# Loading, normalising and quantising in another order where a convolution stage hands over to attention

## The edit

The three q, k, v weight loads get a semaphore of their own and are issued first; then the rows of sequences 0 to 2, then the six other constants. ScalarE splits the weights on the weights' semaphore, normalises sequences 0 and 1, and only then waits for the constants. Normalising sequences 2 and 3 moves from the end of steps 1 and 2 to early in these steps. `silu_norm` of the last sequence moves in step 1 from ahead of the reading out of q and k to behind the Newton step, and its GpSimd part `inv_std(1)` behind the scaling of q and k. The quantiser's six slots move from steps 0 to 5 to steps 4 to 9.

```diff
-    def load(self, sp):
+    def load_weights(self, sp):
         sp.sem_inc(self.arena_free, 1)
         for i, name in enumerate(("WqT", "WkT", "WvT")):
-            sp.dma_start(self.qkv_w_raw[:, :, i * D:(i + 1) * D], self.a[name]).then_inc(self.consts_in, 16)
+            sp.dma_start(self.qkv_w_raw[:, :, i * D:(i + 1) * D], self.a[name]).then_inc(self.qkv_in, 16)
+
+    def load(self, sp):
         sp.dma_start(self.m_rep, self.a["m_rep"]).then_inc(self.consts_in, 16)
...
     def scalar(self, act):
-        act.wait_ge(self.consts_in, 16 * 9)
+        act.wait_ge(self.qkv_in, 16 * 3)
+        act.activation(self.qkv_w[0], self.qkv_w_raw, ACT.Copy).then_inc(self.qkv_w_hi, 1)
+
+    def exponents(self, act):
+        act.wait_ge(self.consts_in, 16 * 6)
         act.activation(self.m_exp, self.m_rep, ACT.Sigmoid).then_inc(self.m_steps, 1)
-        act.activation(self.qkv_w[0], self.qkv_w_raw, ACT.Copy).then_inc(self.qkv_w_hi, 1)
...
         conv.dead_weights(sp, 1)
-        prep.load(sp)
+        prep.load_weights(sp)
         for n in range(3):
             conv.stored(sp, n)
             token_rows(sp, h[:, n], dram["h"][n], h_in[n])
+        prep.load(sp)
         conv.dead_weights(sp, 2)
         quant.load(sp)
...
                 conv.sigmoid_z(act, B - 1)
+            if 0 < s < 3:
+                normalise(s + 1)
...
-            if 0 < s and s + 1 < B:
+            if 3 <= s and s + 1 < B:
                 normalise(s + 1)
 
         for n in range(2):
             normalise(n)
+        prep.exponents(act)
         conv.sigmoid_gate(act, B - 1)
         steps(run)
...
-            if s < 2:
-                conv.inv_std(pool, s, B - 1)
+            if s == 0:
+                conv.inv_std(pool, 0, B - 1)
             if has(1):
...
                                    ).then_inc(qkn_ready, 1)
+            if s == 1:
+                conv.inv_std(pool, 1, B - 1)
...
-            if s < 6:
-                quant.gpsimd(pool, s)
+            if 4 <= s < 10:
+                quant.gpsimd(pool, s - 4)
...
-            if s == 1:
-                conv.silu_norm(dve, B - 1)
             if s == 2:
                 conv.shift(dve, B - 1)
...
                 dve.scalar_tensor_tensor(inv, nr[:], 1.5, inv, ALU.add, ALU.mult).then_inc(inv_ready, 1)
+            if s == 1:
+                conv.silu_norm(dve, B - 1)
...
-            if s < 6:
-                quant.vector(dve, s)
+            if 4 <= s < 10:
+                quant.vector(dve, s - 4)
```

More of the change, by code:

```diff
@@ L125, in __init__ @@
         self.arena_free, self.set, self.built, self.m_steps = sem("arena_free"), sem("a_set"), sem("a_built"), sem("m_steps")
+        self.qkv_in = sem("qkv_in")
         self.qkv_w_hi, self.qkv_w_lo = sem("qkv_w_hi"), sem("qkv_w_lo")
-    def load(self, sp):
+    def load_weights(self, sp):
         sp.sem_inc(self.arena_free, 1)
         for i, name in enumerate(("WqT", "WkT", "WvT")):
-            sp.dma_start(self.qkv_w_raw[:, :, i * D:(i + 1) * D], self.a[name]).then_inc(self.consts_in, 16)
+            sp.dma_start(self.qkv_w_raw[:, :, i * D:(i + 1) * D], self.a[name]).then_inc(self.qkv_in, 16)
+    def load(self, sp):
         sp.dma_start(self.m_rep, self.a["m_rep"]).then_inc(self.consts_in, 16)
@@ L823, in _ @@
         prep.gpsimd(pool)
-        pool.wait_ge(prep.consts_in, 16 * 9)
+        pool.wait_ge(prep.consts_in, 16 * 6)
         def run(s, par, has):
@@ L867, in _ @@
         conv.take_last(dve, B - 1)
-        dve.wait_ge(prep.consts_in, 16 * 9)
+        dve.wait_ge(prep.consts_in, 16 * 6)
         dve.wait_ge(prep.m_steps, 3 + CH)
@@ L961, in _ @@
         pe.wait_ge(prep.built, 3)
-        pe.wait_ge(prep.consts_in, 16 * 9)
+        pe.wait_ge(prep.consts_in, 16 * 6)
         def transposes(dst, src, done):
```

## The computation

```python
# 1. two strided convolutions, gated, normalised, SiLU: (32, 750, 256) -> (32, 375, 256)
z = conv1(x) * sigmoid(adp * conv2(x))
h = silu(layernorm(z) * gamma + beta)
# 2. attention without softmax, 16 heads of 16 features
xn = layernorm(h)
q, k, v = l2norm(xn @ Wq + bq), l2norm(xn @ Wk + bk), xn @ Wv + bv
h = h + ((q @ k.T) / 375 ** sigmoid(m)) @ v @ Wo + bo
# 3. FFN with 4-bit block-quantised weights and 16-bit quantised activations
h = h + ffn(layernorm(h), quantised(w_gate), quantised(w_up), quantised(w_down))
```

## Baseline

| | before |
|---|---|
| median of 3 runs | 2240.2 us (2240.11 to 2241.75) |
| the profiled execution: its own time, its span | 2237.83 us, 2236.1 us |
| PE / DVE / ACT / POOL busy over the span | 96% / 77% / 43% / 38% |
| last convolution product ends | 928.2 us |
| PE busy of 20 us, at 920, 940, 960, 980, 1000 us | 13.99, 11.10, 17.05, 19.16, 19.37 us |
| granted TensorE clock in these stretches | 0.84, 0.73, 0.91, 1.00, 1.00 |
| one attention step later on (transposes at 1036.72, then 1049.75 us) | 13.0 us |

### One profiled run, no edit

One profiled execution on the slowest core, in us unless ns is written; L12 is line 12 of the kernel. 1 busy time (PEld: TensorE's weight loads), 2 busy tenths in 40 slices (PEclk: granted clock), 3 DMA queues, 4 the chain that ended last, 5 costly groups with the idle time before them and its releaser, 6 DMA issues. The chain is left out here.

```text
span 2236.1 us, 28900 instructions
## 1 busy us (share of the span) xinstructions
PE 2149.9 (96%) x10868; PEld 1800.7 (81%) x10868; DVE 1730.8 (77%) x2406; ACT 969.4 (43%) x1217; POOL 850.6 (38%) x903
## 2 busy tenths in 40 slices
PE   7999999999999999789999997899999989997999
PEld 4777777777777777678888886788878868887999
DVE  8766666666666666798888885677789989997776
ACT  4211111111111111246556554677489976655554
POOL 2433333333333333264444442222233323223554
PEclk9999999999999999999999998999999999998999
DMA  4111111111111111412232222576647768768983
GB/s 138 54 42 42 42 42 42 42 42 42 42 42 42 42 42 35 122 46 84 87 101 84 84 91 92 191 254 250 240 168 287 283 251 306 279 245 303 309 304 106
DMA packets 88942, 298.35 MB, mean 133 GB/s; under 512 B 10562, under 2 KB 50754, under 8 KB 77282
## 3 DMA queue, kind: packets, MB, share of 16 engines
q1 hardware_dynamic: 88384, 296.22, 38.2%
q10 hardware_dynamic: 418, 0.26, 0.0%
HBM read 159.74 MB, written 136.70 MB: 133 GB/s over the span
## 5 line engine op out<-in xcount | busy, mean ns | idle before, releaser
L586 PE MATMUL bank<-conv_w,s_part 128*125 128x512 f32 x3840 | 894.5, 395 | 5.4 <-DVE s_part L536 4.5
L586 PEld LDWEIGHTS bank<-conv_w,s_part 128*125 128x125 f32 x3840 | 711.8, 185 | 188.1 <-DVE s_part L536 5.8
L1515 PE MATMUL ffn_pair<-x_part,gu_w 128*128 128x500 f32 x2592 | 594.7, 391 | 21.0 <-ACT ui L1324 8.8
L1515 PEld LDWEIGHTS ffn_pair<-x_part,gu_w 128*128 128x128 f32 x2592 | 488.5, 189 | 127.2 <-ACT ui L1324 9.6
L439 POOL TENSOR_TENSOR stream<-x_raw 128x252 f32<-128x252 f32 x320 | 220.6, 721 | 388.2 <-DVE s_part L536 352.7
L1371 POOL TENSOR_TENSOR x_part<-x_full,x_part 128x1000 fp32r<-128x1000 f32 x70 | 181.0, 2585 | 389.5 <-ACT x_full L1304 369.3
L390 ACT ACTIVATE s_part<-stream 128x1260 fp32r<-128x1260 f32 x64 | 80.4, 1257 | 419.6 <-PE bank L586 399.9
L536 DVE TENSOR_TENSOR s_part<-stream,s_part 128x1260 fp32r<-128x1260 f32 x64 | 94.1, 1471 | 193.8 <-ACT s_part L390 193.8
L1673 PE MATMUL down_bank<-down_w,o_part 128*125 128x256 f32 x1728 | 205.1, 281 | 14.5 <-DVE o_part L1661 14.5
L1673 PEld LDWEIGHTS down_bank<-down_w,o_part 128*125 128x125 f32 x1728 | 204.9, 187 | 14.9 <-DVE o_part L1661 14.9
L980 PE MATMUL bank<-qkv_w,xnT 128*125 128x256 f32 (+1 forms) x1152 | 214.7, 345 | 0.0
(11 more groups left out here) (183 smaller groups left out, 2799.5 us busy)
## 6 DMA issues: line engine op xcount, KB each, us to landing
g_dram<-g SPq DMA_DIRECT2D x24, 1500.0 KB, 5.8
g<-g_dram SPq DMA_DIRECT2D x24, 1500.0 KB, 6.3
o_dram<-g SPq DMA_DIRECT2D x21, 1500.0 KB, 5.9
x_raw<-in_xT SPq DMA_DIRECT2D x128, 187.5 KB, 2.5
h_dram<-h SPq DMA_DIRECT2D x64, 336.0 KB
h_rows<-h_dram SPq DMA_DIRECT2D x64, 336.0 KB
gs_dram<-gs SPq DMA_DIRECT2D x24, 750.0 KB, 3.9
gs_rows<-gs_dram SPq DMA_DIRECT2D x24, 750.0 KB, 7.4
```

What stands on the lines that cost most here:

```text
L586: mm = pe.matmul(conv_bank(s, i)[0:TOK], s_part[a_][:, c, ph, POS[i], grp:grp + TOK], conv_w[b_][:, w, POS[i]], start=(first and j == 0), ...
L1515: mm = pe.matmul(dst, gu_w[a_][:, c, w0:w0 + 128], parts[b_][:, c], start=(c == 0 and i == 0), stop=(c == CH - 1 and i == 2))
```

## On the chip

New time over old: 0.9982, so close to no change.

| | before | after |
|---|---|---|
| median of 15 runs each | 2240.82 us | 2236.64 us |
| ratio of the times | | 0.9982, 95% interval 0.9975 to 0.999 |
| the profiled execution: its own time, its span | 2237.83, 2236.1 us | 2237.7, 2236.0 us |
| transposes that begin step 1 | 935.07 us | 931.81 us |
| step 2 | 953.64 us | 942.38 us |

The account below looks back on a forecast made before the run. TensorE was taken to bound the kernel, but to wait on VectorE and ScalarE chains between 928.2 and about 980 us. 7 us gained less 4.5 given back made 2.5 us net: 2237.5 us, range 2232.5 to 2241.5 us.

Parts of the forecast that it names:

- a difference within 0.2%: Whole kernel: time within 0.2% of before, chance 0.58; faster by over 0.2% had 0.35, slower by over 0.2% had 0.07.
- The forecast 7 us won and 4.5 given back: Attention: 7 us gained by step 4, 4.5 us given back by the quantiser's first three slots in full steps; net 2.5 us.
- TensorE waits on chains between 928 and 980 us: From the last convolution product (928.2 us) to about 980 us TensorE waits on VectorE and ScalarE; elsewhere only steps 4 to 9 change.
- At the hand-over little is won: 1.2 us.: Convolution to attention: constants land near 928.5 us, VectorE's step 0 waits for the mask until about 932.6 instead of 933.9 us.
- q and k are read out near 943 us: Step 1: read-out near 943 instead of 947.3 us, sequence 1's products near 948 instead of 954.8 us.
- The forecast wait for the rows of sequence 3: Later SiLU delays sequence 31's store, behind which sequence 3's loads queue, so step 3 should start 6 us early.
- 4.5 us are given back in the first three slots: Full steps: quantiser slots of 2.4, 2.4 and 3.4 to 5.5 us cost 1, 1.3 and about 2.2 us.
- It ends slower if the constants land at 931 us: Slower case: constants at 931 us and roundings colliding with GpSimd's multiplies; gain 4 us, price 8, time 2244 us.

## Afterwards

### Why the prediction was right

**The result.** The change took 0.18% off the kernel (ratio 0.9982, interval 0.9975 to 0.999; 2236.6 us against 2240.8); forecast were 2237.5 us and a difference within 0.2% as the likeliest case. The main cause: in attention's first steps TensorE waits less, because the loads are issued in the order weights, rows, constants, and because the last sequence's SiLU and the normalising of two sequences stand elsewhere within steps 1 and 2. With either of these two put back alone, 4.9 or 4.6 us are lost by step 12 and the kernel is as slow as before (ratios 0.9999 and 1.0007). The third move, of the quantiser, wins time and gives it back: in the trace step 4 begins 9.4 us earlier (972.4 against 981.8 us), 5.7 us of it only because the quantiser has left the first steps, and 5.5 us are given back where its first three slots (a slot is a sixth of its work, one behind each step) now stand in full steps (excesses of 0.6, 0.5 and 4.2 us, 5.3 in all, and 0.1 us more for the last three). That leaves 4.0 us, which holds from step 11 on. At the FFN's start the two traces are 5.0 us apart, but the last microsecond arises in one step near the end that took 13.7 to 14.9 us in eight traces of these kernels: it is scatter (the trace of before had the longest).

The time is met better than its parts. The forecast 7 us won and 4.5 given back; the traces have 9.4 and 5.5. The two errors point opposite ways, and that they partly cancel is luck. Small slips of the sums are in it too: 928.5 and 3.9 make 932.4 us and not 932.6, and 2240.2 less 2.5 is 2237.7 and not 2237.5.

**"TensorE waits on chains between 928 and 980 us, and only there and in steps 4 to 9 can the change act."** Right: from step 12 until the last steps the distance of the two traces is constant at 3.97 us.

**"At the hand-over little is won: 1.2 us."** Mis-sized, and the step that missed most. It was right that the head mask behind the late constants would set the start, and VectorE did wait 1.65 us for it. But the constants were in at 927.9 us instead of the estimated 928.5, and the mask was done 2.7 us later instead of 3.9: its two GpSimd operations took 1.20 us instead of 2.44. They had been slowed by VectorE subtracting the weights at the same time, and this subtraction had moved away: they took 2.44 us in all three traces with it beside them and 1.20 us in all five without. The gain was 3.3 us. How much hung on it two runs showed: with the loads and their wait put back alone, the FFN started 5.4 us later and the kernel took as long as before the change (ratio 0.9999); with only the order put back, it started 4.7 us later (ratio 1.0). The order counts, since rows issued last landed at 928.0 us and everything behind them on ScalarE followed: there the mask was done at 933.6 us. Of what the first of these losses has above 3.3 us, 1.8 lie in the products of sequence 2, which took 8.32 us at a granted clock of 0.77, instead of 6.55 at 1.00.

**"q and k are read out near 943 us, the products of sequence 1 begin near 948, step 3 six microseconds early, seven gained by step 4."** Right in mechanism, short in size: 941.4 us, 946.4 us, 7.3 us and 9.4 us. With the SiLU and the normalising put back alone, the read-out began at 943.9 us, the products at 951.4 us, and the FFN 4.4 us later (ratio 1.0007). The forecast wait for the rows of sequence 3 behind the later store was there (7.3 us on ScalarE). The part left out was the clock: TensorE ran sequence 2's products in 6.55 us at a granted clock of 1.00, where it had been 8.07 us at 0.79. Why it was granted there is not settled: the idle time just ahead does not tell, since with the quantiser put back the same 2.10 us stood ahead of products that took 8.10 us.

**"4.5 us are given back in the first three slots: 1, 1.3 and 2.2 us."** Near in sum, 5.3 us, and wrong in its parts: 0.6, 0.5 and 4.2. The prediction had put the third slot's work at 3.4 to 5.5 us and priced it near the low end; the high end came. Slot 2 has a reduction and a rounding together, 5.4 us of work, and the rounding took 3.06 us because GpSimd's multiply had started 0.6 us ahead of it. With the roundings one step later, the step with the third reduction cost 0.5 us instead of 4.2, the rounding took 0.93 us, and the FFN started 3.6 us earlier (ratio 0.9967). That kernel parts the rounding both from the reduction and from the multiply, so what each is worth is not shown. The Trainium skill, in "SBUF — State Buffer", section "Who interferes with whom", has VectorE and GpSimd share a port pair that the first to issue holds for its whole instruction: "Issue order, not op shape, decides who blocks." This case's traces agree, in both orders. Behind the multiply, the rounding ended only 0.8 us after it. With the rounding one step later it came first, took 0.93 us, and it was GpSimd that waited: its addition on 125x3 elements, begun 0.16 us behind the rounding, took 0.82 us instead of 0.19 and ended 0.05 us after it.

**Was moving the quantiser a gain?** Hardly, by the forecast (it gives back 4.5 of 7 us), and so it was. With the quantiser put back alone, step 4 began 5.7 us later, but step 12 only 0.3 and the FFN 0.9 us (ratio 0.998, against 0.9982 with the whole change). Moved alone in the kernel before, it cost 3.3 us (ratio 1.0016): there the first steps waited anyhow, and VectorE's work was cheap in them.

**The parts do not add up.** Starting with the quantiser late (FFN at 1408.0 us), the loads alone gave 3.9 us, SiLU and rows alone 2.9, both together 8.35. Each shortens waits of the same chain, and the clock that is granted behind it differs from run to run of these kernels: sequence 2's products took 8.32 us with SiLU and rows alone moved, and 6.54 and 6.55 us with the loads alone and with both. How much of the surplus is the clock was not isolated.

**"It ends slower if the constants land at 931 us and the roundings collide with GpSimd's multiplies: gain 4 us, price 8."** Half of the condition came. The first rounding did collide (3.06 us), the other two did not (0.95 us each), and the price was 5.5 us. The constants were in at 927.9 us. The run nearest to the other half, with only the order of the loads back, had the mask's work begin at 931 us and ended level with the kernel before.

### What to carry to other kernels

At a hand-over between stages, order the loads on a queue by who needs them first, and follow each load through the engine that consumes it: a constant that is needed late can still be on the path if a short chain (here sigmoid, power, mask) hangs on it. Work moved out of waits into full steps costs what exceeds VectorE's slack there, 1.3 to 1.9 us in a 13 us step of this kernel (1.7 us of work cost 0.4, 2.4 us cost 0.5 to 0.6, 2.7 us cost 1.1 to 1.4, 5.4 us cost 4.2), so spread it in pieces below the slack. And look at what runs on GpSimd at the moment when a VectorE piece will issue, since one collision here lengthened a piece of 0.95 us by 2.1 us.

### What the runs showed of the hardware

- The same rounding of 128x1536 elements on VectorE took 0.93 to 0.96 us where no GpSimd operation had begun ahead of it, and 3.05 to 3.11 us when GpSimd's multiply of that size (2.8 us) had just begun. Even a VectorE operation on 125x3 elements took 1.79 us behind a GpSimd addition of 1.84 us, against 0.15, and a GpSimd operation on 125x3 elements 1.61 us behind a VectorE multiply of 1.72 us, against 0.19. The 128x1536 reduction took 1.72 to 1.74 us, alone or beside GpSimd's 2.81 us multiply.
- TensorE's 36 products of one sequence took 6.55 us at a granted clock of 1.00. After idle times of 2 to 4 us they took up to 8.87 us in the changed kernel (mean granted clock 0.71) and 9.29 us with the roundings moved (0.68), where the clock was granted partly at its lower level of 1.2 GHz, but not after each: 6.55 us after 3.13 us of idleness with the loads put back. So a few microseconds of waiting may cost up to 2.7 us more behind them.
- The last of the 128 KB bias loads landed 6.8 us after its issue in the kernel before, with the weights ahead of it and the rows behind it on the queue; the first of them took 4.1 us.
